# Turning k ahead of q, interleaving its copies with the squares, and moving the exps, in a windowed-attention stack on one core

**Profile.** One profiled execution on the slowest core, in us unless ns is written; L12 is line 12 of the kernel. 1 busy time (PEld: TensorE's weight loads), 2 busy tenths in 40 slices (PEclk: granted clock), 3 DMA queues, 4 the chain that ended last, 5 costly groups with the idle time before them and its releaser, 6 DMA issues. The chain is left out here.

```text
span 4661.2 us, 94992 instructions
## 1 busy us (share of the span) xinstructions
PE 3791.3 (81%) x32642; PEld 2894.4 (62%) x32642; DVE 3276.7 (70%) x6539; ACT 2983.8 (64%) x5852; POOL 2213.0 (47%) x2780
## 2 busy tenths in 40 slices
PE   5775888888888888888888888888888888888886
PEld 3453666666666666666666666666666666666664
DVE  7996766676676676676676676677676676677665
ACT  5563666666666666666666666666666666666665
POOL 2333545454445454445454455454455454455452
PEclk8997999999999999999999999999999999999998
DMA  1001000000000000000000000000000000000000
GB/s 45 0 0 33 21 0 0 0 1 4 22 0 0 0 1 4 22 0 0 0 1 4 22 0 0 0 1 4 22 0 0 0 1 4 3 0 0 0 0 19
DMA packets 29088, 27.30 MB, mean 6 GB/s; under 512 B 8596, under 2 KB 26306, under 8 KB 27618
## 3 DMA queue, kind: packets, MB, share of 16 engines
q1 hardware_dynamic: 28898, 24.85, 2.1%
HBM read 22.75 MB, written 2.10 MB: 5 GB/s over the span
## 5 line engine op out<-in xcount | busy, mean ns | idle before, releaser
L1130 POOL TENSOR_TENSOR b_qk<-b_qk,b_other 128x512 f32<-128x512 f32 x768 | 968.0, 1281 | 1486.8 <-DVE b_other L885 1486.8
L1137 POOL TENSOR_TENSOR b_qk<-b_qk,b_inv 128x512 f32<-128x512 f32 x768 | 776.6, 1042 | 526.8 <-DVE b_inv L923 526.8
L1227 PEld LDWEIGHTS b_mix<-b_y,b_wvo 128*128 128x128 f32 x6144 | 750.5, 203 | 129.8 <-ACT b_y L1019 125.4
L1227 PE MATMUL b_mix<-b_y,b_wvo 128*128 128x128 f32 x6144 | 786.9, 290 | 52.1 <-ACT b_y L1019 52.1
L1019 ACT ACTIVATE b_y<-b_mix 128x512 f32<-128x512 f32 x768 | 417.0, 595 | 519.0 <-PE b_mix L1197 517.8
L945 DVE TENSOR_REDUCE b_total<-b_prob 128x8 f32<-128x512 f32 x384 | 245.6, 681 | 601.1 <-ACT b_prob L1084 601.0
L1197 PE MATMUL b_mix<-b_probT,b_keys 64*128 64x256 f32 x3072 | 530.4, 407 | 156.0 <-ACT b_y L1019 150.9
L883 DVE TENSOR_TENSOR b_qk<-b_proj,b_table 128x512 f32<-128x512 f32 x768 | 525.4, 684 | 156.0 <-ACT b_sq L1001 153.3
L1197 PEld LDWEIGHTS b_mix<-b_probT,b_keys 64*128 64x128 f32 x3072 | 319.5, 186 | 343.1 <-ACT b_y L1019 261.8
L885 DVE TENSOR_TENSOR b_other<-b_proj,b_table 128x512 f32<-128x512 f32 x768 | 522.2, 680 | 0.0
L888 DVE TENSOR_REDUCE b_ss<-b_sq 128x8 f32<-128x512 f32 x768 | 486.7, 675 | 0.0
(11 more groups left out here) (218 smaller groups left out, 6410.5 us busy)
## 6 DMA issues: line engine op xcount, KB each, us to landing
b_wqk<-in_Wqkv_dram SPq DMA_DIRECT2D x6, 1024.0 KB, 5.2
b_wvT<-in_WvT_dram SPq DMA_DIRECT2D x6, 512.0 KB, 7.8
b_wo<-in_Wo_dram SPq DMA_DIRECT2D x6, 512.0 KB, 9.8
a_xin<-in_xT_dram SPq DMA_DIRECT2D x1, 2048.0 KB, 7.7
a_xtok<-in_x_dram SPq DMA_DIRECT2D x8, 256.0 KB, 6.8
out_dram<-c_tok SPq DMA_DIRECT2D x8, 256.0 KB, 2.3
b_wqk<-in_W_dram SPq DMA_DIRECT2D x6, 341.0 KB, 3.0
b_qk_scale<-in_qk_scale_dram SPq DMA_DIRECT2D x6, 128.0 KB, 5.1
```

Source lines behind the costliest of these rows:

```text
L1130: pool.tensor_tensor(qk[:, i, j, :], qk[:, i, j, :], other[:, j, :], ALU.add).then_inc(rope_summed.sem, 1)
L1137: pool.tensor_tensor(x, x, inv[:, i, 8 * j:8 * j + 8].unsqueeze(2).to_broadcast([P, 8, DH]), ALU.mult).then_inc(normed.sem, 1)
L1227: mm = pe.matmul(mix[:, 0, 0:P], wvo[:, 2 * c + h, :], y[:, c, h, :], start=(h == 0 and c == 0), stop=(h == 1 and c == PAIRS - 1))
```

**Timings so far.**

- time, median of 3 executions: 4670.07 us (4667.22 to 4673.89)
- profiled execution, its own time: 4663.03 us
- span of its profile: 4661.2 us
- mean granted TensorE clock: 0.96 of full
- busy: TensorE matmul / weight load: 3791.3 us (81%) / 2894.4 us (62%)
- busy: VectorE, ScalarE, GpSimd: 3276.7 (70%), 2983.8 (64%), 2213.0 us (47%)
- VectorE L945 (sum of exps) waiting for ScalarE's exp: 601.0 us in 191 waits
- ScalarE L1019 (copies of the mix) waiting for TensorE: 517.8 us in 339 waits
- ScalarE L1063 (log) waiting for VectorE L908: 248.3 us in 145 waits

**Task.**

```python
def local_attention(q, k, v):          # q, k, v: b, h, n, d; window w = 32
    bk2, bv2 = (look(bk), look(bv))    # each window sees itself and the one before
    sim = jnp.einsum('bhwie,bhwje->bhwij', bq, bk2) * QK_SCALE
    sim = jnp.where(mask, -jnp.finfo(sim.dtype).max, sim)
    attn = jax.nn.softmax(sim, -1)
    out = jnp.einsum('bhwij,bhwje->bhwie', attn, bv2)

def attn_layer(x, Wqkv, qs, ksc, Wo):
    q = l2norm(q) * qs
    k = l2norm(k) * ksc
    q = q * cos * scale + rotate_half(q) * sin * scale
    k = k * cos * inv + rotate_half(k) * sin * inv
    out = local_attention(q, k, v)
    return out.transpose(0, 2, 1, 3).reshape(b, n, INNER) @ Wo

for i in range(DEPTH):
    x = attn_layer(shift_tokens(x), ...) + x
    x = ffn_layer(shift_tokens(x), ...) + x
```

**Modification.** No arithmetic is added or removed; four orders change.

- k (j = 2, 3) is normalised, turned and copied ahead of q (0, 1), by the list TURNS. So the two single copies of q are the last, where the two pairs of half-width copies of k were.
- ScalarE alternates: copies of k's first half, square(2), k's second half, square(3), then q's two halves, then the staging of the next tile and the copy of the keys. TensorE projects j = 2, 3 right behind the first two turns, and turns the keys behind all four.
- VectorE adds the residual behind the rotations and sums of q (j = 1) instead of at the head of the tile.
- ScalarE runs the first exp ahead of the first two copies of the mix (`place(0)`, `place(1)`) and the second exp right behind them, where both came behind all four.

```diff
+TURNS = (2, 3, 0, 1)
@@ VectorE
-                    if (new or t < 3) and (prev or t >= 3):
-                        wait(dve, attn_projected, n - 3)
-                        at = PAD + P * ((t - 3) % TILES)
-                        x = at_slot(slice(0, P), s if t >= 3 else before)[:, at:at + P]
-                        dve.tensor_tensor(x, x, mix[:, 0, 0:P], ALU.add).then_inc(attn_added.sem, 1)
+                    def add_attention():
+
+                        if (new or t < 3) and (prev or t >= 3):
+                            wait(dve, attn_projected, n - 3)
+                            at = PAD + P * ((t - 3) % TILES)
+                            x = at_slot(slice(0, P), s if t >= 3 else before)[:, at:at + P]
+                            dve.tensor_tensor(x, x, mix[:, 0, 0:P], ALU.add).then_inc(attn_added.sem, 1)
+
+                    if not cur:
+                        add_attention()
...
+                            if j == 1:
+                                add_attention()
@@ ScalarE
-                    def place_qk(j):
-                        o = (t - 1) % 2
-                        wait(act, qk_turned, n - 1, j)
+                    def place_qk(p):
+                        o, j = (t - 1) % 2, TURNS[p]
+                        wait(act, qk_turned, n - 1, p)
...
                     if l1:
                         place_qk(0)
+                    if cur:
+                        square(2)
+                    if l1:
                         place_qk(1)
+                    if cur:
+                        square(3)
+                    if l1:
+                        place_qk(2)
+                        place_qk(3)
                     if cur and t < TILES - 1:
                         stage(t + 1, s)
...
                         act.activation(keys[:, t, :, :].rearrange("p w d -> p (w d)"), mix[:, 1, :], ACT.Identity).then_inc(keys_placed.sem, 1)
-                        square(2)
-                        square(3)
...
-                    if l1:
-                        place_qk(2)
-                        place_qk(3)
...
+                        wait(act, subtracted, n - 1, 0)
+                        act.activation(prob[:, 0:8, :], prob[:, 0:8, :], ACT.Exp).then_inc(exped.sem, 1)
                     if l2:
                         place(0)
                         place(1)
+                    if l1:
+                        wait(act, subtracted, n - 1, 1)
+                        act.activation(prob[:, 8:16, :], prob[:, 8:16, :], ACT.Exp).then_inc(exped.sem, 1)
...
                     if l2:
                         place(2)
                         place(3)
-                    if l1:
-                        for j in range(2):
-                            wait(act, subtracted, n - 1, j)
-                            act.activation(prob[:, 8 * j:8 * j + 8, :], prob[:, 8 * j:8 * j + 8, :], ACT.Exp).then_inc(exped.sem, 1)
@@ GpSimd, the normalisation
-                    for j in range(4):
+                    for j in TURNS:
@@ TensorE
-                    def turn_qk(j):
-                        wait(pe, normed, n - 1, j)
-                        if j >= 2:
-                            wait(pe, qk_placed, n - 1, j - 2)
+                    def turn_qk(p):
+                        j = TURNS[p]
+                        wait(pe, normed, n - 1, p)
+                        if p >= 2:
+                            wait(pe, qk_placed, n - 1, p - 2)
                         elif l2:
-                            wait(pe, p_placed, n - 2, j)
+                            wait(pe, p_placed, n - 2, p)
...
                         turn_qk(1)
                     if cur:
+                        project(2, t)
+                        project(3, t)
+                    if l1:
+                        turn_qk(2)
+                        turn_qk(3)
+                    if cur:
                         wait(pe, tokens_doubled, n)
...
-                        project(2, t)
-                        project(3, t)
                     if l1:
-                        turn_qk(2)
-                        turn_qk(3)
                         score(0)
                         score(1)
```

**Effect.** Run time went up by 3.2%.

The changed kernel takes 4817.15 us (median; 4811.89 to 4825.09) against 4668.65 us for the kernel before in the same rounds: a ratio of 1.0318, 95% interval 1.03 to 1.0337. That is 148.5 us slower, where 38 us faster was forecast.

The account below looks back on a forecast made before the run. No engine was full; a loop through TensorE and ScalarE set the tile's period. Savings of 1.5 us a sequence less about 0.7 at t = 3 left about 0.8, times 48: 38 us faster, 4632 us, range 4575 to 4700.

Parts of the forecast that it names:

- VectorE's long wait for the exps is off the path: VectorE's wait lies beside the TensorE and ScalarE loop that sets a tile's period; earlier exps alone buy almost nothing.
- At t = 3 the copies will wait for the subtraction and an exp, 1.6 us: At t = 3 the mix's copies wait for the late first subtraction and a 0.6 us exp: 1.6 us lost.
- The low clock gives 0.9 us back at t = 3: At t = 3 the output projection, coming later, may miss part of the 1.2 GHz stretch: valued at 0.9 us.
- In ordinary tiles the exp slips in free, and 0.35 us is won in each of t = 0 and 1: Scores open at about 2011.25 instead of 2011.46, and the second half loses its wait: about 0.35 us saved in each.
- At t = 2 about 0.8 us is won by the staging of the feed-forward off the path: At t = 2 the 1.26 us staging leaves the path to the scores, part returning before log and exp: 0.8 us saved.
- The sum: 1.5 us a sequence saved at t = 0 to 2, about 0.7 lost at t = 3: about 0.8 us over 48 sequences.
- strongest case for the other side: TensorE's longer pause at t = 3 keeps the clock low; 1.6 us or more lost, other gains halved: 4705 us.

**Why the prediction was wrong.**

The main cause is the first exp ahead of the first copies of the mix on ScalarE. Moved alone in the kernel before, the exps cost 172 us (4841.6 against 4669.5 us). With them back and all else changed, the kernel took 4539.1 us, against 4817.2 us: 278 us. The prediction saw this wait at t = 3, but weighed it at 0.7 us a sequence: 1.6 us for the wait, less 0.9 us for a shorter stretch at the low clock. That step failed. The wait is 2.2 us, and the low clock took another 0.85 us there instead of giving time back.

A second cause adds to it. GpSimd's subtraction for the next tile, between its second and third sum, now waits for ScalarE's later staging. The last two sums come late and lie over a small VectorE operation on the way to the subtraction of the row maximum. At t = 0, 1 and 2 that operation takes 1.07 us instead of 0.20. In the other tiles too, the exp then holds up the copies; the prediction has no term for this. So the whole came out at 148 us slower:

| | GpSimd's subtraction where it was | moved behind the fourth sum |
|---|---|---|
| exps as changed | 4817.2 | 4656.5 |
| exps behind the copies | 4539.1 | 4492.3 |

The exps cost 278 us in one column and 164 us in the other, the latter close to the 172 us of their own. The difference, 114 us, is the interaction, and by the mean intervals it lies at t = 0, 1 and 2. In the first column the exps cost 0.77, 1.00 and 1.26 us there, in the second 0.39, 0.00 and 0.10. At t = 3 they cost 2.65 and 2.96 us, with or without the late sums. With the exps behind the copies, GpSimd's late order costs 47 us.

Point by point:

- **VectorE's long wait for the exps is off the path.** Right. With the exps alone moved it fell from 601.0 to 191.8 us, and the intervals of t = 1 and 2 stayed as they were (18.12 and 20.67 us, before 18.09 and 20.71).
- **At t = 3 the copies will wait for the subtraction and an exp, 1.6 us.** Right in kind, too small. By the medians, the first copy starts 17.49 us after the start of the previous output projection, where it was 15.29: 2.20 us. The prediction's own readings give about 2.0 us (a subtraction that ends at 2055.7, plus 0.6 for the exp, less the copies' start at 2054.27); it doesn't say why it took 1.6. With the exps alone moved, and all small VectorE operations short, the start is at 17.49 us too, so the long operations are not why it is 2.20. They take away what the rest of the change wins at t = 3: with the exps behind the copies the first copy starts at 15.30 us, and with GpSimd's subtraction moved as well at 14.53. With the exps back at t = 3 alone, 143 us of the 278 were back.
- **The low clock gives 0.9 us back at t = 3.** This term had the wrong sign. The output projection did not escape (median 5.48 us, before 5.32), and the second half of the mix, which had run at full clock, came into the low stretch: from the first copy to the projection 3.39 us instead of 2.54, 0.85 us lost. TensorE had stood idle 4.5 us ahead of it, before 1.8 us. In all, the low clock in the layers grew from 208 to 435 us. Its price: with 2.3 us of repeated matmuls in the idle stretch of t = 3 the low clock fell by 85 us and the time by 32 us. At that rate the extra 227 us would be about 85 us of the loss, an estimate from one run. In each record the granted clock is either 0.50 or 1.00; values between are means over a window. The Trainium skill, "TensorE: Matmul & The Clock Gate", section "What's actually happening", has the same two states, 1.2 and 2.4 GHz.
- **In ordinary tiles the exp slips in free, and 0.35 us is won in each of t = 0 and 1.** At t = 1 the gain was there and larger: with the exps behind the copies the first copy starts at 15.23 us instead of 15.74, 0.51 us. At t = 0 none came (mean interval 29.92 us, before 29.83). That the exp is free failed through the instant of the subtraction. Its start at t = 1 (median) is 14.57 us in the changed kernel, and 13.77 with GpSimd's subtraction moved behind the fourth sum, where the small operation takes about 0.2 us instead of 1.07. In the changed kernel the exp holds the copies until 15.82 us; with GpSimd's subtraction moved they started at 15.23 us with the exp in front. This held for t = 1 and 2. At t = 0, 1 and 2 together, 135 us of the exps' 278 lie, low clock included.
- **At t = 2 about 0.8 us is won by the staging of the feed-forward off the path.** Right in direction and too small: with the exps back the mean interval fell from 20.71 to 18.29 us. By the medians the first copy starts 1.81 us earlier (15.23 us, before 17.04). Besides, the 65 us of low clock that lay in this interval before were gone. That the staging is the reason was not tried by itself. The changed kernel kept about half of the gain (19.55).
- **The sum.** The parts other than the exps were worth 130 us, where the prediction had 1.5 us times 48, 72 us. Against them stood not 0.7 but 2.84 us at t = 3, and losses at t = 0 and 1. Its strongest case for the other side named a lasting low clock at t = 3 and gains at half, 4705 us (its own terms, 1.6 less 0.75 us times 48, give 4711); the ordinary tiles' own losses were missing from it.

Nothing in the prediction follows the staging, put behind q's copies on ScalarE, to GpSimd, which it holds between its second and third sum, nor to VectorE beside the late sums. The trace of the kernel before could not show the long operation, but it showed that the short one (0.22 us, from 2013.55) ended only 0.05 us behind a GpSimd sum.

What stays open: how much of the 135 us of t = 0, 1 and 2 is clock and how much is waiting was not tried apart. Nor was it tried how the 130 us of the rest divide among the order of k and q, the alternation with the squares, the later staging and the later residual add.

**What to carry to other kernels.**

On an in-order engine, an instruction moved ahead of others hands them its own wait: check when its input is ready in every stage of the loop, not only in the usual tile (here t = 3, with its norm statistics, gave the largest loss, 2.84 us a sequence). Idle time that another engine spends waiting for the moved instruction may have been free: here 409 us less of it, with the exps alone moved, bought nothing. When one engine's order moves, follow the instructions behind the next wait on each engine that depends on it, and ask what they will overlap.

**What the runs showed of the hardware.**

- A VectorE tensor_scalar on 128x32 or even 128x4 fp32 values in SBUF, beside a GpSimd tensor_tensor in SBUF, lasts until the GpSimd instruction ends: 1.07 and 0.82 us on average instead of 0.20 and 0.17, and all 140 of the first that took over 0.6 us end within 0.1 us of the end of a GpSimd sum. With the GpSimd sums out of its way the first took 0.20 us again. The wait is counted as busy time, so it stands in no list of waits; VectorE's busy time rose by 179 us with no instruction added.
- The other side is seen too. GpSimd's one-column addition took 0.63 us on average instead of 0.20 (192 times). VectorE's multiplication of two SBUF operands (L958) now falls at the same time: all 185 additions over 0.4 us end within 0.1 us of the end of one. With the exps alone moved the addition took 0.54 us, with the exps back 0.20. L958 itself took 755 ns instead of 717, for which no run shows the cause. The changed kernel's groups:

```profile
L958 DVE TENSOR_TENSOR b_prob<-b_prob,b_total 128x512 f32<-128x512 f32 x384 | 274.8, 755 | 6.6
...
L1135 POOL TENSOR_TENSOR b_pool_pause<-ident 128x1 f32<-128x1 f32 x192 | 121.7, 634 | 0.0
```

- A shorter idle stretch did not reliably keep TensorE's clock: with the idle time at t = 3 cut from 4.5 to 2.3 us, the second half of the mix was still slow (over 1.8 us) in 28 of 48 sequences, where it had been in 47, and 350 us at the low clock were left in the layers.
